# A decoder layer on one core: retention's second half in other banks for groups 0 to 2, maxima subtracted for both sequences at once, and new orders on all engines

## The diff under test

- Groups 0 to 2 (`BACK_IN_T = 3`) make their queries, keys, `sc`, `o` and `ms` in `TT` in place of `GG` (`BK(g)`). Their `xt` and `v` wait only for the copies of the group before. `t0` of group 0, the first to use `TT` for scores, waits for `gr` and `lm` of group 2. The fillers `fa` write `SS` in place of `TT`.
- Groups 1 and 2 (`KV_IN_M`) make keys and values in bank M. `kv:1` no longer waits for `qr:0`; `wo` of these groups waits for `qr` of the group before; `pv0:0` waits for `kr:2`.
- A unit of `t` and `pv` is now a quarter of the heads for both sequences. The scores are the same eight matmuls, in another order; the maxima are subtracted in four matmuls of 256 columns in place of eight of 128. The channels of `bv` and `xo` are permuted for it on the host.
- SP's `ck` and `cq` wait for each part by itself (three, three and two DMAs) in place of the last part for all eight.
- All five orders are new. Fillers fall from 40 to 28 (`fa`), 54 to 10 (`fd`) and 90 to 32 (`fk`). DVE hands to POOL `xn:1`, `xn2:1`, `qb:0`, `og:0`, `og:1`, `xy:3`, `z3:4`, `xy:6` and some smaller steps, and takes `z3:6`, `sp:0`, `sp:1`, some copies (`ga`, `ot`, `k1`) and others.

```diff
+BACK_IN_T = 3
+KV_IN_M = (1, 2)
...
-    t1:7 lg:5 fk:27 t2:7 fk:28 t3:7 rk:5 fk:29 fk:30 pv0:7 pv1:7 fk:31 fk:32 fk:33 fk:34 fk:35 pt:7 fk:36 fk:37
+    ot:6 t1:7 xo:6 zt:5 t2:7 lg:5 t3:7 rk:5 fk:13 pv0:7 pv1:7 fk:14 fk:15 fk:16 pt:7 fk:17 fk:18 fk:19 fk:20 fk:21
...
+        def BK(g):
+            return TT if g < BACK_IN_T else GG
+
+        def KV(g):
+            return M if g in KV_IN_M else K
...
             def ck(g):
                 par = g % 2
-                sp.wait_ge(N["k3_set"], g + 1)
                 after(sp, N["t_done"], 4 * (g - 1))
-                for c in range(8):
-                    sp.dma_start(ks[par][c:P:8, :, :], k_part[K_PART[c]][par][:, :]).then_inc(ks_in[par], 16)
+                for signal, part in (("k1_set", 0), ("k2_set", 1), ("k3_set", 2)):
+                    sp.wait_ge(N[signal], g + 1)
+                    for c in range(8):
+                        if K_PART[c] == part:
+                            sp.dma_start(ks[par][c:P:8, :, :], k_part[part][par][:, :]).then_inc(ks_in[par], 16)
...
             def xt(g):
                 pe.wait_ge(N["xn1_set"], g + 1)
-                after(pe, N["gate_set"], g - 1)
-                if g == 1:
-                    pe.wait_ge(N["gcopy_set"], 1)
+                if g > BACK_IN_T + 1:
+                    pe.wait_ge(N["gate_set"], g - 1)
+                else:
+                    after(pe, N["gcopy_set"], g)
...
             def qk(g):
-                pe.wait_ge(N["v_set"], fronts(g))
+                if g < BACK_IN_T:
+                    pe.wait_ge(N["xt1_out"], g + 1)
+                    after(pe, N["lnms_set"], g)
+                else:
+                    pe.wait_ge(N["v_set"], fronts(g))
...
-                pe.matmul(G1[:, 0:T], E("q"), xn1_t[g % 2][:, :], start=True, stop=True)
+                pe.matmul(BK(g)[:, 1, 0:T], E("q"), xn1_t[g % 2][:, :], start=True, stop=True)
...
-                pe.wait_ge(N["krest_set"], g + 1)
+                if g in KV_IN_M:
+                    pe.wait_ge(N["qrest_set"], g)
+                else:
+                    pe.wait_ge(N["krest_set"], g + 1)
...
-                after(pe, N["qrest_set"], g)
+                if g - 1 in KV_IN_M and g in KV_IN_M:
+                    pe.wait_ge(N["krest_set"], g)
+                elif g in KV_IN_M:
+                    pe.wait_ge(N["dve_set"], 1)
+                else:
+                    after(pe, N["qrest_set"], g)
...
-                    for i in range(8):
+                    for i in range(4):
                         half, j = i % 2, i // 2
                         stack_rows = slice(half * STACK, (half + 1) * STACK)
-                        mm = pe.matmul(TU(g, unit)[0:KEYS, half, j * L:(j + 1) * L], sel[stack_rows, 4 * u + j, :],
-                                       max_t[par][stack_rows, b * L:(b + 1) * L], start=False, stop=(j == 3))
+                        mm = pe.matmul(TU(g, unit)[0:KEYS, half, j * T:(j + 1) * T], sel[stack_rows, 2 * unit + j, :],
+                                       max_t[par][stack_rows, :], start=False, stop=(j == 1))
```

More of the change, by code:

```diff
@@ L822, in t @@
             def t(unit):
-                b, u = divmod(unit, 2)
                 def piece(g):
                     par = g % 2
-                    if g not in DOUBLED or unit == 0:
-                        after(pe, N["exp2_set"], 4 * g + unit)
+                    if g == 0 and unit == 0:
+                        pe.wait_ge(N["gate_set"], BACK_IN_T)
+                        pe.wait_ge(N["lnms_set"], BACK_IN_T)
+                    elif g not in DOUBLED or unit == 0:
+                        pe.wait_ge(N["exp2_set"], 4 * g + unit)
                     elif unit == 1:
@@ L860, in piece @@
                         pe.wait_ge(N["vaug_set"], g + 1)
-                    pe.wait_ge(N["exp2_set"], 4 * g + 2 * b + 2)
-                    for u in range(2):
+                    pe.wait_ge(N["exp2_set"], 4 * g + 2 * part + 2)
+                    for b in range(GROUP):
+                        at = (2 * b + part) * L
                         for j in range(2):
                             for i in range(4):
-                                pair = 4 * u + i
-                                half, low = divmod(2 * pair + j, HALF_HEADS)
-                                at = (b * 2 + u) * L
+                                half, u = divmod(i, 2)
+                                pair = 4 * half + 2 * part + u
                                 mm = pe.matmul(M[TILE * i:TILE * i + 2 * SUMS, at:at + L],
@@ L930, in fa @@
                     pe.wait_ge(N["warm_set"], 1)
-                pe.matmul(TT[:, 1, :], warm[:, 0:P], warm[:, :], start=True, stop=True)
+                pe.matmul(SS[:, 1, :], warm[:, 0:P], warm[:, :], start=True, stop=True)
             def fd(i):
@@ L1372 @@
     put(late, LATE, "xq", a["L0_xattn_wq"].T[:, by_depth])
-    put(late, LATE, "xo", a["L0_xattn_wo"].T)
+    put(late, LATE, "xo", a["L0_xattn_wo"].T[by_unit])
     put(late, LATE, "gate", a["L0_ffn_gate_weight"].T)
```

163 lines of the change are left out of this document (82 added, 81 removed).

## What the kernel has to compute

```python
x = x + retention(layernorm(x))            # gated linear attention: 4 heads, chunks of 64
x = x + cross_attention(layernorm(x), ctx) # 16 heads of depth 8 over 120 keys
x = x + experts(layernorm(x))              # top-1 of 8 experts, hidden 512, gelu

# retention, for each head and chunk
qg, kg = q * exp(b) * scale, k * exp(-b)   # b: running sum of log-sigmoid gates
A = (qg @ kg.T) * causal
o = qg @ state + A @ v
o = o / rms(o) * norm_w * g * sigmoid(g)
# cross attention
out = softmax(q @ k.T / sqrt(8)) @ v       # q, k, v with biases
# experts
top1 = argmax(logits); rank = tokens of that expert before this one
token = token + prob[top1] * expert[top1](token)
```

## The kernel as it stood

| | us |
|---|---|
| median of three runs | 251.37 (250.09 to 252.34) |
| the profiled execution, its own time | 249.55 |
| its span, first to last instruction | 247.7 |

### Profiler output for the unedited kernel

How to read it: one execution, slowest core, us unless ns; L and a number is a source line. 1 busy time by engine, 2 the same in 40 slices (tenths; PEclk the granted TensorE clock), 3 DMA queues, 4 the chain that set the end, 5 groups by cost and what they waited for, 6 DMA issues and landing times.

```text
span 247.7 us, 6605 instructions
## 1 busy us (share of the span) xinstructions
PE 221.0 (89%) x2422; PEld 158.4 (64%) x2422; DVE 153.7 (62%) x423; ACT 143.4 (58%) x300; POOL 146.3 (59%) x210
## 2 busy tenths in 40 slices
PE   1988979897998998989989988999899989999980
PEld 0564657566576777767666766575566444899980
DVE  2478797984979886798798776765664630022130
ACT  2488868796969878868836555442344230654410
POOL 2065968476648878558985858036608471055664
PEclk9999999999999999999999999999999999999998
DMA  6920022164035434244244343136101914811000
GB/s 220 334 45 8 12 71 73 48 180 142 3 83 136 121 85 129 75 119 120 68 103 111 121 132 105 39 85 204 55 3 45 295 67 123 221 56 32 32 27 23
DMA packets 32912, 24.47 MB, mean 99 GB/s; under 512 B 11825, under 2 KB 29619, under 8 KB 32880
## 3 DMA queue, kind: packets, MB, share of 16 engines
q1 hardware_dynamic: 31600, 21.18, 31.0%
q0 software_dynamic: 1280, 2.87, 3.3%
HBM read 9.88 MB, written 6.32 MB: 65 GB/s over the span
## 4 chain that ended last, share of the span: by engine, by line
PE 53%; DVE 14%; issue 13%; POOL 6%; DMA 5%; SPq 4%; ACT 3%; POOLq 0%; DVEq 0%; ACTq 0%
PE bank_k L941 3%; PE bank_g L698 3%; PE bank_s L963 3%; PE bank_g L936 3%; PE bank_k L761 3%; PE bank_g L741 3%; PE bank_m L868 3%; PE bank_t L837 2%; DVE max_neg L1220 2%; DMA slots<-rows,to_slot 2%; PE bank_s L807 2%; PE bank_k L974 2%; SPq L566 2%; PE bank_t L963 2%; DVE att L1185 2%
## 5 line engine op out<-in xcount | busy, mean ns | idle before, releaser
L1220 DVE TENSOR_REDUCE max_neg<-bank_s 128x8 f32<-128x960 f32 x30 | 34.5, 1152 | 10.1 <-PE bank_s L807 8.9
L1080 ACT ACTIVATE prob<-bank_t 120x1024 f32<-120x1024 f32 x30 | 30.6, 1020 | 11.6 <-PE bank_t L847 10.6
L941 PE MATMUL bank_k<-warm 128*128 128x512 bf16 x90 | 23.8, 379 | 0.0
L628 POOL DMA_INDIRECT slots<-rows,to_slot x16 | 16.5, 1029 | 5.2 <-issue 5.2
L868 PE MATMUL bank_m<-prob,v_aug 120*18 120x128 f32 x512 | 17.3, 274 | 0.9 <-issue 0.7
L936 PE MATMUL bank_g<-warm 128*128 128x512 bf16 x54 | 16.1, 380 | 0.0
L421 POOL TENSOR_TENSOR g_sp<-g_rel,o_work 128x512 f32<-128x512 f32 x8 | 10.3, 1286 | 9.0 <-ACT o_work L1046 8.9
L868 PEld LDWEIGHTS bank_m<-prob,v_aug 120*18 120x18 f32 x512 | 13.1, 97 | 3.7 <-issue 2.7
L807 PE MATMUL bank_s<-ks,qs 64*128 64x120 bf16 x240 | 11.9, 215 | 3.9 <-issue 2.9
L807 PEld LDWEIGHTS bank_s<-ks,qs 64*128 64x128 bf16 x240 | 6.9, 94 | 12.2 <-issue 10.8
L490 POOL TENSOR_SCALAR rows<-x,mv,rs 128x128 f32<-128x128 f32 x14 | 11.1, 797 | 3.9 <-DMA slots<-rows,to_slot 3.5
(11 more groups left out here) (198 smaller groups left out, 619.4 us busy)
## 6 DMA issues: line engine op xcount, KB each, us to landing
qs<-q_part SPq DMA_DIRECT2D x64, 64.0 KB
ks<-k_part SPq DMA_DIRECT2D x64, 60.0 KB, 2.0
slots<-empty SPq DMA_DIRECT2D x8, 258.0 KB, 3.5
wi_e<-in_wi SPq DMA_DIRECT2D x8, 256.0 KB, 3.7
wo_e<-in_wo SPq DMA_DIRECT2D x8, 256.0 KB, 4.0
...
```

Of the source, the lines that this page charges most:

```text
L628: pool.indirect_dma_start(out=slots, out_offset=bass.IndirectOffsetOnAxis(ap=to_slot[par][:, b:b + 1], axis=0), in_=rows[par][:, b, :], in ...
L941: pe.matmul(K[:, :], warm[:, 0:P], warm[:, :], start=True, stop=True)
L1080: act.activation(prob[b][:, 8 * u:8 * u + 8, :].rearrange("p h t -> p (h t)"), TU(g, unit)[0:KEYS, :, :].rearrange("p a t -> p (a t)"), AC ...
L1220: dve.tensor_reduce(max_neg[:, b, :, 4 * u:4 * u + 4], SU(g, unit)[:, :, 0:4 * KEYS].rearrange("p a (h k) -> p a h k", h=4), AX.X, ALU.max ...
```

## A guess before measuring

No engine bounds the whole span; gains come from the start, the steady stage's idle 17% and two latency-bound stretches. Terms -4 - 1 - 2 - 1 - 6 - 1.5 = -15.5 take 251.37 to 235.9 us, range 231 to 240.

## On the chip

Run time went down by 6.8%.

The changed kernel takes 234.87 us, median of four runs (232.66 to 237.10); the kernel before, beside it, 251.86. The ratio is 0.932, 95% interval 0.921 to 0.943: 17 us faster. The forecast was 235.9.

The account below looks back on a forecast made before the run.

Parts of the forecast that it names:

- Start -4: Up to group 0's first maximum: earlier gating, query parts and the second bank save 4 us, ACT then holding.
- `kv:1` in bank M, 0: Keys in bank M remove the wait for `qr:0`; keys are not late in the start, so 0 us.
- Maxima 0: Score maxima subtracted in four matmuls for eight: PE works the same columns, so 0; bounds 0 to -5.9 us.
- Groups 0 to 1, -1: From group 0's first maximum to group 1's: query parts leave earlier, -1 us (+1 to -3).
- Steady stage, -2: Groups 1 to 5: idle time of DVE shrinks by 2 of 12.4 us.
- The bound of -10: Steady stage, groups 1 to 5: the largest gain allowed, 10 us, if DVE is 95% busy.
- 5 to 6, -1: Between first maxima of groups 5 and 6: score phase plus copy to logits, 16.7 to 15.6 us.
- 6 to 7, -6: Between first maxima of groups 6 and 7: period falls from 19.7 us to bank M's round, about 13.7.
- Drain -1.5: Group 7's first maximum to the slots' read: `xy:6` fills a wait, group 5's writes come earlier, -1.5 us (+2 to -3).
- Fillers 0, clock 1.00: On PE, 114 fewer fillers count 0 by themselves; granted clock stays 1.00, below that after 180 would be wrong.
- rival 4: Clock falls with few PE fillers in the drain, some 6.5 us of its path doubling: 242.4 us; chance 0.05.
- Rivals 1 to 3: Lead not kept, 243.9 us (0.17); steady stage fills up, 228.5 (0.15); scores and bank M one chain, 257.9 (0.07).

Follow-up runs that it names:

- parts_undone: Changed kernel, but SP waits for the last part before issuing any of a group's eight DMAs: 261.52 us, ratio 1.036 to the kernel before.
- old_orders: Changed kernel's code under the five old orders, keys of groups 1 and 2 in bank_k, six start fillers left out: 248.87 us, ratio 0.997.
- keys_in_k: Changed kernel with the keys of groups 1 and 2 made in bank_k again, their copies moved behind them: 242.54 us, ratio 0.971.
- zeros_early: Changed kernel with three key and query buffers and SP's four last zero writes moved behind group 1's queries: 229.85 us, ratio 0.918 to the kernel before.

## Looking back

### Why the prediction was right, and where not

The sum was right (-15.5 against -17.1 in the trace), and the start, where the most careful working went, came out to 0.3 us. That the rest adds up so well is in part luck: start, 0 to 1, the steady stage and the end gained 5.2 us more than forecast, 5 to 6, 6 to 7 and the drain 3.6 less.

- **Start -4:** -4.3. `qk:0`'s gated keys at 15.4 (15.6 forecast), the parts and the second bank: parts_undone takes 3.6 of the 4.3 away, old_orders all. "What then holds is ACT" is not what the trace shows: from 31.7 on PE goes through to the first scores (40.82) without a wait of more than 0.2 us, while the queries, issued up to 38.99, land just before, at some 40.4 by the median (an estimate).
- **`kv:1` in bank M, 0:** not borne out. I asked only whether keys were late; the bank is shared with `wo`, and keys_in_k lost 3.1 us at group 0 and 6.0 at group 1, of which the bank's share is not known.
- **Maxima 0:** right up to group 4; behind it not parted from the clock to better than some 2 us. The first reading of its undoing, 3%, was mostly the clock.
- **Groups 0 to 1, -1:** -3.0. The reason given, "parts of the queries leave earlier", is only half of it: what ends last is DVE's order, the first maximum behind the mask of group 3, 7.6 us earlier. Without the early parts the queries end last, and the step takes 17.7 us.
- **Steady stage, -2:** -4.6. I named the right queue, "sixteen issues of 0.63 us", and then let it go, because it is the same "in either kernel", and asked for idle time of DVE instead. The queue is at the edge of the path, and both parts of its ring shrank (4.5 to 3.8 and 14.1 to 13.7). What gave the 4.6 us is not isolated: undoing the parts, or the orders, takes them away, while loosening the ring alone adds nothing. (The bound of -10 is -9.2 by its own numbers, 62.05/0.95.) The Trainium skill's rule on the shared ports ("SBUF — State Buffer", "Who interferes with whom") did not bring the -2 to 0: DVE's work in the stage fell from 62.05 to 59.81 us, while its steps moved both ways (the scan from 1314 to 989 ns, the product of the keys with the chunk's decay from 282 to 539).
- **5 to 6, -1:** the sign was wrong, +1.0. "Four maxima and 7.6 from copy to logits" is a chain that is done in time (`f0:3` ends at 141.3); SP's queue is last, and DVE waits 1.47 us for the scores.
- **6 to 7, -6:** -5.3. The mechanism was right: the maximum no longer stands behind logits and ranks but right behind one `f0` in each round of bank M. But the round from `f0:3` to `f0:4` (`r_max` at 140.26 and 156.32) took 16.1 us, not 13.7, since on PE it stood behind group 6's scores, which waited for the queries; only because group 6's maximum waited 1.47 us too is the step 14.4. The queries of group 7 end within 0.4 us of the round, so that either would give this time. With three buffers the round takes 13.3 us and the step 13.5, near the 13.7 of the prediction.
- **Drain -1.5:** -0.6. The wait ahead of the last normalisation on POOL went from 3.46 to 0.70 us, as said, but the way from there to the last write takes 0.6 us longer (6.7 in place of 6.1). Here the clock has just fallen; in zeros_early, where the last logits still run at full clock, it takes 5.8.
- **Fillers 0, clock 1.00:** the sign of failure that the prediction named, a clock below 1.00 after 180, did appear (0.50 from 181.2 to 191.5). It cost little in the profiled run, since the tokens were waited for in most of that time; rival 4 had the mechanism, and its 6.5 us, for which it names no rows, were too dear for this kernel. Its reading of the start does not hold: the first five fillers took 0.46 us each, but the granted clock before, from 0 to 9 us, is 1.00.
- **Rivals 1 to 3:** the lead was kept, 7.3 us at group 1 and 11.9 at group 5. The steady stage did not fill up (DVE 86% of 69.9). Scores and bank M did not become one chain; the slow kernel of this study, parts_undone, came from an SP that waits, and from the clock behind these waits.

What holds the start to a tenth, what gave the steady stage its 4.6 us, and how the 6 us of keys_in_k divide, stays open.
